# All eight experts' weights scaled and split during the diffusion steps and kept in DRAM

**Profile.** One profiled execution on the slowest core, in us unless ns is written; L12 is line 12 of the kernel. 1 busy time (PEld: TensorE's weight loads), 2 busy tenths in 40 slices (PEclk: granted clock), 3 DMA queues, 4 the chain that ended last, 5 costly groups with the idle time before them and its releaser, 6 DMA issues.

```text
span 1456.1 us, 20833 instructions
## 1 busy us (share of the span) xinstructions
PE 1318.2 (91%) x6449; PEld 712.5 (49%) x6449; DVE 661.4 (45%) x1375; ACT 436.1 (30%) x813; POOL 118.7 (8%) x183
## 2 busy tenths in 40 slices
PE   3279867999999989999999999999999999838997
PEld 2135544555555565444444444444444555416775
DVE  2379686555555422222222222222222555557676
ACT  0133364444454421111111111111112222235644
POOL 2032531000000000000000000000000000004221
PEclk9689997999999999999999999999999999959999
DMA  4310021111111110222222222222222111020000
GB/s 131 115 48 1 9 79 33 34 41 36 33 35 42 34 55 31 72 74 76 75 71 74 77 73 72 74 77 74 72 74 74 59 60 61 0 65 19 18 25 28
DMA packets 42107, 80.18 MB, mean 55 GB/s; under 512 B 2350, under 2 KB 21971, under 8 KB 42074
## 3 DMA queue, kind: packets, MB, share of 16 engines
q1 hardware_dynamic: 40596, 78.01, 16.1%
q10 hardware_dynamic: 1078, 1.43, 0.3%
q0 software_dynamic: 400, 0.33, 0.1%
HBM read 59.95 MB, written 19.81 MB: 55 GB/s over the span
## 4 chain that ended last, share of the span: by engine, by line
PE 78%; DVE 7%; issue 5%; ACT 4%; SPq 3%; DMA 2%; POOL 1%; DVEq 0%; ACTq 0%; POOLq 0%
PE ps L1502 46%; PE ps L1397 10%; PE ps L1413 9%; PE ps L1615 4%; ACT big L719 2%; SPq L349 2%; PE ps L1483 2%; DMA region<-in_src 1%; PE ps L1547 1%; PE ps L1597 1%; PE ps L1464 1%; PE ps L1323 1%; PE ps L1284 1%; PE ps L1289 1%; ACT big L724 1%
## 5 line engine op out<-in xcount | busy, mean ns | idle before, releaser
L1502 PE MATMUL ps<-big,region 125*128 125x512 f16 x3125 | 678.4, 379 | 0.0
L1502 PEld LDWEIGHTS ps<-big,region 125*128 125x128 fp8e4 x3125 | 305.6, 98 | 363.5
L960 DVE SCALAR_TENSOR_TENSOR region<-ps,deg,region 125x256 f32<-125x256 f32 x125 | 60.3, 482 | 376.4 <-ACT region L611 376.4
L611 ACT ACTIVATE region<-ps,deg 125x256 f32<-125x256 f32 x150 | 70.9, 473 | 444.5 <-PE ps L1502 441.3
L1397 PE MATMUL ps<-region 128*128 128x125 f16 x625 | 170.7, 405 | 10.4 <-DVE deg L980 10.4
L1413 PE MATMUL ps<-big,region 125*128 125x512 f16 x625 | 167.8, 387 | 0.0
L627 ACT ACTIVATE region<-ps 125x375 fp8e4<-125x375 f32 x200 | 118.7, 594 | 148.5 <-PE ps L1397 147.3
L938 DVE TENSOR_TENSOR region<-region 128x3072 f16<-128x3072 f16 (+1 forms) x50 | 99.8, 1998 | 73.0 <-PE ps L1397 72.3
L1397 PEld LDWEIGHTS ps<-region 128*128 128x128 f16 x625 | 87.5, 140 | 67.2 <-DVE deg L980 10.5
L1413 PEld LDWEIGHTS ps<-big,region 125*128 125x128 fp8e4 x625 | 67.5, 108 | 68.5 <-issue 1.1
L526 POOL COPY acc<-region 125x256 f32 x25 | 10.0, 400 | 1043.1 <-ACT region L688 1043.1
(11 more groups left out here) (241 smaller groups left out, 990.4 us busy)
## 6 DMA issues: line engine op xcount, KB each, us to landing
region<-counts SPq DMA_DIRECT2D x125, 390.6 KB
counts<-region SPq DMA_DIRECT2D x25, 390.6 KB
windows<-region SPq DMA_DIRECT2D x1, 3328.0 KB, 14.3
x<-in_x SPq DMA_DIRECT2D x5, 625.0 KB
term_dram<-acc SPq DMA_DIRECT2D x1, 3125.0 KB
out<-region SPq DMA_DIRECT2D x25, 125.0 KB
big<-in_e_w SPq DMA_DIRECT2D x4, 512.0 KB, 3.7
w_kv<-in_w_kv ACTq DMA_DIRECT2D x1, 512.0 KB, 3.7
```

What stands on the lines that cost most here:

```text
L611: act.activation(lo_part[:, j, :], banks(j % 3)[0:P, D:2 * D], ACT.Copy, scale=deg[0:P, bass.ds(at, 1)]).then_inc(S["low_part"], 1)
L960: dve.scalar_tensor_tensor(u_sum[:, j, :], banks(j % 3)[0:P, 0:D], deg[0:P, bass.ds(at, 1)], lo_part[:, j, :], ALU.mult, ALU.add).then_inc ...
L1502: ins = mm(banks(j % 3)[:, :], stage[0:P, j, 128 * c:128 * c + 128].bitcast(F8), u[src][:, c, :], start=(c == 0), stop=(c == T - 1))
```

**Starting point.**

| what | before |
|---|---|
| median of 3 runs, us | 1454.58 |
| the profiled execution, its own time, us | 1458.0 |
| its span in the trace, us | 1456.1 |
| mean granted TensorE clock, share of full speed | 0.957 |
| TensorE busy, us (share) | 1318.2 (91%) |
| VectorE busy, us (share) | 661.4 (45%) |
| ScalarE busy, us (share) | 436.1 (30%) |
| GpSimd busy, us (share) | 118.7 (8%) |

**Reference program.**

```python
x = x + gnn(xn, src, dst) + mix(xn)          # gnn: 6 steps of term = A @ term / i; out += term
y = layernorm(x)
logits = mean(y, axis=1) @ Wr + br           # one row, 8 experts
top_w, top_i = top_k(routing(logits), 2)
h = gelu(y @ W1[e] + b1[e])                  # (256 x 512), the two chosen e
out = sum_e top_w[e] * (h @ W2[e] + b2[e])   # (512 x 256)
x = x + layernorm(out + y) * gamma + beta
```

**Change tried.** The two chosen experts' weights are no longer scaled and split after the routing. All 16 weight matrices (8 experts, W1 and W2, a unit each of 128 x 1024 fp32) are worked on during diffusion steps 2 to 4 (`k` 1 to 3), four units in each of the first four rounds of a step. In step 2 GpSimd's queue loads each unit and VectorE finds its largest magnitudes. In the last round of step 3 TensorE turns and spreads the maxima and VectorE makes the powers of two, now one scale for each expert and matrix. In step 4 each unit is loaded again, ScalarE writes the high half, VectorE the low half, and GpSimd's queue stores both to DRAM as one fp16 block. After the routing the sync engine loads the blocks of the chosen experts; VectorE reads the chosen indices and picks their scales. The scale of the routing weight, which was multiplied into W2, is now multiplied into the hidden layer's scale. The loops over steps 2 to 5 are written out step by step on TensorE, ScalarE and VectorE. The biases of all experts are loaded once more at the start of the kernel (`b1_all`).

```diff
+        halves_dram = dram("halves_dram", (2, NX, 128, 2 * KC * FF), F16)
...
+        b1_all = sb("b1_all", [128, NX * FM]).rearrange("p (e m) -> p e m", e=NX)
...
-        w1e = big[:, o1:o1 + 2 * KC * FF].rearrange("p (e k f) -> p e k f", e=2, k=KC)
-        w2e = big[:, o1 + 2 * KC * FF:o1 + 2 * KC * FF + 2 * FM * D].rearrange("p (e m f) -> p e m f", e=2, m=FM)
+        w1_at = big[:, o1:o1 + 2 * KC * FF]
+        w2_at = big[:, o1 + 2 * KC * FF:o1 + 4 * KC * FF]
+        w1_hi, w1_lo = (w1_at.bitcast(F16).rearrange("p (e a k f) -> p a e k f", e=2, a=2, k=KC)[:, h] for h in range(2))
+        w2_hi, w2_lo = (w2_at.bitcast(F16).rearrange("p (e a m f) -> p a e m f", e=2, a=2, m=FM)[:, h] for h in range(2))
...
+            for h in range(2):
+                sp.wait_ge(unit_out[h], 16 * NX)
+            for h, (to, w_sem) in enumerate(((w1_at, w1_in), (w2_at, w2_in))):
+                for e, x in enumerate(chosen):
+                    part = to[:, e * KC * FF:(e + 1) * KC * FF].bitcast(F16)
+                    sp.dma_start(part, halves_dram[h, bass.ds(x, 1), :, :].rearrange("o p f -> p (o f)")).then_inc(w_sem[e], 16)
+                    if h == 0:
+                        sp.dma_start(b1e[:, e, :], a["e_b1"][bass.ds(x, 1), :, :].rearrange("o p m -> p (o m)")).then_inc(w_sem[e], 16)
+                    else:
+                        sp.dma_start(b2e[:, e, :], a["e_b2"][bass.ds(x, 1), :].to_broadcast([P, D])).then_inc(w_sem[e], 16)
...
+            unit_src = (a["e_w1"], a["e_w2"])
+            def unit_load(h, e):
+                pool.dma_start(w_in_turn[h].rearrange("p (k f) -> p k f", k=KC if h == 0 else FM),
+                               unit_src[h][bass.ds(e, 1), :, :, :].rearrange("o k p f -> p (o k) f")).then_inc(unit_in[h], 16)
+            def unit_store(h, e):
+                pool.dma_start(halves_dram[h, bass.ds(e, 1), :, :].rearrange("o p f -> p (o f)"),
+                               w_halves[h].rearrange("p a f -> p (a f)")).then_inc(unit_out[h], 16)
+            pool.wait_ge(S["or_done"], T)
+            for h in range(2):
+                unit_load(h, 0)
+            with pool.Fori(1, NX) as e:
+                for h in range(2):
+                    pool.wait_ge(S["most_part"], 2 * e - 1 + h)
+                    apart(pool)
+                    unit_load(h, e)
+            for h in range(2):
+                pool.wait_ge(S["most_part"], 2 * NX - 1 + h)
+                unit_load(h, 0)
+            with pool.Fori(1, NX) as e:
+                for h in range(2):
+                    pool.wait_ge(S["low_half"], 2 * e - 1 + h)
+                    apart(pool)
+                    unit_store(h, e - 1)
+                    unit_load(h, e)
+            for h in range(2):
+                pool.wait_ge(S["low_half"], 2 * NX - 1 + h)
+                unit_store(h, NX - 1)
...
+            def act_step(k, high_of):
+                def tile(i, j):
+                    n = T * k + R * i + j
+                    low(n, R * i + j, j)
+                    high(n, R * i + j, j, (k - 1) % 2)
+                with act.Fori(0, ROUNDS - 1) as i:
+                    for j in range(R):
+                        tile(i, j)
+                        if high_of and j < 4:
+                            e, h = 2 * i + j // 2, j % 2
+                            act.wait_ge(unit_in[h], 16 * (NX + e + 1))
+                            after(act, unit_out[h], 16 * e)
+                            act.activation(w_halves[h][:, 0, :], w_in_turn[h], ACT.Copy,
+                                           scale=scales_all[:, bass.ds(2 * NX * h + e, 1)]).then_inc(S["high_part"], 1)
+                for j in range(R):
+                    tile(ROUNDS - 1, j)
+            act_step(1, False)
+            act_step(2, False)
+            act.wait_ge(S["scale_kept"], 2)
+            act_step(3, True)
+            act_step(4, False)
+            for h in range(2):
+                act.wait_ge(unit_out[h], 16 * NX)
...
-                act.activation(w1_hi[:, e, :, :], w1e[:, e, :, :], ACT.Copy, scale=scale3[:, 0:1]).then_inc(S["halves_high"], 1)
+                act.wait_ge(w1_in[e], 32)
...
-                            act.wait_ge(S["w2_scaled"], b + 1)
-                            act.activation(w2_hi[:, b, :, :], w2e[:, b, :, :], ACT.Copy).then_inc(S["halves_high"], 1)
...
+            def dve_step(k, unit):
+                def tile(i, j):
+                    new_term(T * k + R * i + j, R * i + j, j, k, (k - 1) % 2)
+                with dve.Fori(0, ROUNDS - 1) as i:
+                    for j in range(R):
+                        tile(i, j)
+                        if unit and j < 4:
+                            unit(2 * i + j // 2, j % 2)
+                for j in range(R):
+                    tile(ROUNDS - 1, j)
+            def unit_most(e, h):
+                dve.wait_ge(unit_in[h], 16 * e + 16)
+                dve.tensor_reduce(most[:, 2 * h, bass.ds(e, 1)], w_in_turn[h], AX.X, ALU.max,
+                                  apply_absolute_value=True).then_inc(S["most_part"], 1)
+            def unit_low(e, h):
+                dve.wait_ge(S["high_part"], 2 * e + h + 1)
+                dve.scalar_tensor_tensor(w_halves[h][:, 1, :], w_in_turn[h], scales_all[:, bass.ds(2 * NX * h + e, 1)],
+                                         w_halves[h][:, 0, :], ALU.mult, ALU.subtract).then_inc(S["low_half"], 1)
+            dve_step(1, unit_most)
+            dve.wait_ge(S["most_part"], 2 * NX)
+            link(dve.tensor_reduce(most[:, 3, :], b1_all, AX.X, ALU.max, apply_absolute_value=True))
+            dve.scalar_tensor_tensor(most[:, 1, :], most[:, 0, :], 256.0, most[:, 3, :],
+                                     ALU.mult, ALU.add).then_inc(S["maxima_ready"], 1)
+            with dve.Fori(0, ROUNDS - 1) as i:
+                for j in range(R):
+                    new_term(2 * T + R * i + j, R * i + j, j, 2, 1)
+            top, inv = top_col[:, 0:1], top_col[:, 1:2]
+            n_top = 3 * NX
+            for j in range(R):
+                if j == 1:
+                    dve.wait_ge(S["scales_turned"], 1)
+                    link(dve.tensor_reduce(top, banks(5)[0:n_top, 0:128], AX.X, ALU.max))
+                    link(dve.tensor_scalar(top, top, TINY, None, ALU.max))
+                    link(dve.tensor_scalar(top.bitcast(I32), top.bitcast(I32), 0x7F800000, None, ALU.bitwise_and))
+                    link(dve.reciprocal(inv, top))
+                    link(dve.tensor_scalar(top_col[:, 2:2 + n_top], ident[0:n_top, 0:n_top], inv, 2.0 ** 13, ALU.mult, ALU.mult))
+                    dve.tensor_scalar(top_col[:, 2 + n_top:2 + 2 * n_top], ident[0:n_top, 0:n_top], top, 2.0 ** -13,
+                                      ALU.mult, ALU.mult).then_inc(S["maxima_ready"], 1)
+                if j == R - 1:
+                    dve.wait_ge(S["scales_turned"], 2)
+                    dve.tensor_copy(scales_all[:, :], banks(5)[:, 128:128 + 2 * n_top]).then_inc(S["scale_kept"], 1)
+                    dve.wait_ge(S["scale_kept"], 2)
+                new_term(2 * T + T - R + j, T - R + j, j, 2, 1)
+            dve_step(3, unit_low)
+            dve_step(4, None)
+            for h in range(2):
+                dve.wait_ge(unit_out[h], 16 * NX)
...
-            for e in range(2):
-                link(dve.tensor_reduce(biggest[:, 4 + e:5 + e], w1e[:, e, :, :], AX.XY, ALU.max, apply_absolute_value=True))
-            link(dve.tensor_reduce(biggest[:, 3:4], b1e, AX.XY, ALU.max, apply_absolute_value=True))
-            link(dve.tensor_tensor(biggest[:, 0:1], biggest[:, 4:5], biggest[:, 5:6], ALU.max))
-            dve.scalar_tensor_tensor(biggest[:, 1:2], biggest[:, 0:1], 256.0, biggest[:, 3:4],
-                                     ALU.mult, ALU.add).then_inc(S["maxima_ready"], 1)
-            scales(0, 2, 0, 1)
...
-                dve.scalar_tensor_tensor(w1_lo[:, e, :, :], w1e[:, e, :, :], scale3[:, 0:1], w1_hi[:, e, :, :],
-                                         ALU.mult, ALU.subtract).then_inc(S["halves_low"], 1)
...
-                link(dve.tensor_reduce(biggest[:, 6 + e:7 + e], w2e[:, e, :, :], AX.XY, ALU.max, apply_absolute_value=True))
+            chosen = [dve.value_load(small_i[0:1, 2 + e:3 + e], min_val=0, max_val=NX - 1) for e in range(2)]
+            unscales = scales_all[:, 3 * NX:6 * NX].rearrange("p (a e) -> p a e", a=3)
+            for e, x in enumerate(chosen):
+                link(dve.tensor_copy(pick[:, e, :], unscales[:, :, bass.ds(x, 1)].rearrange("p a o -> p (a o)")))
+            dve.tensor_scalar(gelu_scale, pick[:, :, 0], 1.0 / Y_SCALE, None, ALU.mult).then_inc(S["scale3_ready"], 1)
+            link(dve.tensor_tensor(inv_q, pick[:, :, 1], pick[:, :, 2], ALU.mult))
+            link(dve.tensor_reduce(out_scale[:, 0:1], inv_q, AX.X, ALU.max))
+            link(dve.reciprocal(out_scale[:, 1:2], out_scale[:, 0:1]))
+            dve.scalar_tensor_tensor(hid_scale, topw, out_scale[:, 1:2], pick[:, :, 2],
```

(104 more changed lines are left out.)

7 lines of the change are left out of this document (removed).

**Forecast.** The prediction took a serial chain after the routing and TensorE alone during the diffusion steps as the bounds. Its sum was 1454.6 - 8.6 - 3.5 + 1 = 1443.5 us, likely between 1439 and 1449.5 us.

**Outcome.** Run time went down by 0.73%.

The changed kernel takes 1443.71 us (median of 5 runs, 1441.22 to 1445.46) against 1453.25 us for the kernel before in the same session; the ratio is 0.9927 (95% interval 0.9909 to 0.9944).

What follows compares the result with a forecast made beforehand.

Steps and rivals of the forecast that it cites:

- W1, forecast 8.6 us: After the routing: blocks land at about 1289.7 and the first expert product starts there, not at 1298.33; gain 8.6 us.
- W2, forecast 3.5 us: After the first expert product: the second starts an estimated 18 us later instead of 21.4 us; gain about 3.5 us.
- The new work hidden, forecast 1 us: In steps `k`=1 and `k`=3: one unit per tile should hide; TensorE's transposition and small product add about 1 us.
- The DMA rival, forecast 1465 us: In `k`=3 about 230 GB/s; late transfers, 64 us of ScalarE waits, a third reaching TensorE: about 1465 us; chance slower 0.06.
- The rest of the tail unchanged: After the start of the second expert product: the rest of the tail stays, with no gain or cost.

**Why the prediction was right in its sum, and where its account fell short.**

The forecast was 1443.5 us, within 1439 to 1449.5 us, and the kernel took 1443.71 us. That the two agree to 0.2 us is luck: the forecast took 11.1 us off 1454.58 us, and the kernel took 9.5 us off the 1453.25 us that the kernel before needed in the same session. In a second session it took off 11.1 us.

**The main cause.** After the routing, the kernel waited for the weights to land, for their largest magnitudes, for the scale products through TensorE, and for the split, one after the other, before the first expert product; a second round of maxima, scale products and splitting, for W2, stood ahead of the product with W2. With the scales and halves made ahead, the long run of products with W2 starts 21.6 us after the first expert transfer is issued instead of 33.9 us. These 12.3 us on the path are the gain; the medians fell by 9.5 us in one session and 11.1 us in another. The slower clock at the start of the expert products has no part in it: both kernels begin the expert products at half clock and lose an estimated 2.8 and 2.9 us by it (granted 0.50 for 5.6 us before; 0.50 for 3.5 us and 0.65 for 3.3 us after).

**W1, forecast 8.6 us.** The step was: the blocks of halves land as soon as the fp32 weights did, and the first product starts there. From the issue to the first product it was 12.52 us and is 3.98 us, so 8.5 us. The scales of the chosen experts, which VectorE now only picks, were ready before the landing, as the step said.

**W2, forecast 3.5 us.** The step was: without the W2 halves to wait for, the product with W2 starts an estimated 18 us after the first product, for which no working was given. This distance fell from 21.38 to 17.63 us, so 3.75 us.

**The new work hidden, forecast 1 us.** The step was: the loads, maxima, splits and stores of all sixteen matrices hide under TensorE in the diffusion steps, and only a transposition and a small product cost time. With the new work in the steps but the old preparation after the routing, the kernel took 1455.82 us against 1455.84 us. From the first product of the second diffusion step to the product with the routing weights the changed trace is 0.56 us longer, so the two scale products cost about half of the 1 us allowed.

**The DMA rival, forecast 1465 us.** It was: transfers arrive late and hold ScalarE 2 us beyond its spare time for each of 16 units in both the step with the maxima and the splitting step, and a third of that reaches TensorE. In the step with the maxima ScalarE has no work on the units, and VectorE, which has it, waited for none. In the splitting step the first half happened: with a DMA share of 0.55, ScalarE waited for eight units, 13.3 us in all. The second half didn't happen, but the margin was small: the longest of these waits was 2.2 us, and with it ScalarE still had 0.40 us to spare ahead of its next tile, of 2.7 us where the unit was in time. TensorE stayed busy for 134.0 of 134 us.

**The rest of the tail unchanged.** This step missed by 1.8 us in the traces: from the start of the product with W2 to the end it was 136.4 us and is 134.6 us. In the kernel before, the second expert round ran at a granted clock of 0.69 and 0.74 from 1337 to 1343 us, after TensorE had been idle for 2.2 us. The kernel with the new work but the old preparation had full clock there and took 134.8 us, so this belongs to the execution and not to the change. The execution traced before took 1458.0 us by its own time, more than any of the five timed ones, so the 13.6 us between the two traces are 2.5 to 4.1 us more than the medians show.

**What the account got wrong is that each part has its gain by itself.** It took 8.6 us for W1 and 3.5 us for W2 and added them. Each was right as a distance on the path, and so was their sum, but they are not what each half of the change is worth. With W1 prepared late again the kernel took 8.8 us more than the changed one, as the account says. With W2 prepared late again it took 9.2 us more, where the account gives 3.5 us. Each half alone brings the kernel before, of 1455.84 us in that session, only to 1453.5 and 1453.9 us, about 2 us of the 11 us. The reason is that the W1 chain had hidden the landing of W2: with only W1 taken from DRAM as halves, the first product came 8.6 us sooner, but W2 was there only 7.2 us after its issue, and its maxima and scale products kept TensorE standing for 5.3 us behind the third product, where it had been 1.8 us. TensorE then came back at half clock (granted 0.50 for 4.1 us), and the way from the first to the W2 product grew from 21.4 to 26.2 us. With these maxima and scale products taken out as well, and only the W2 split left late, the kernel took 1445.21 us. The Trainium skill, page "TensorE: Matmul & The Clock Gate", section "HAM oscillation — how this bites in real kernels", describes such a pattern, a wait for data that is paid again in slow matmuls behind it; this trace agrees, with 0.85 us busy in 5.4 us and then the clock at 0.50.

**What the account also left out.** It put the W1 and W2 work in one term each. With only the scales found ahead, and the split of both matrices left after the routing, the kernel took 1444.70 us, ratio 0.9935 (0.9913 to 0.9957), against 0.9921 for the full change in its own session. About 10 of the 12.3 us are the maxima and scale chains; storing the halves, with 8.4 MB stored and 8.4 MB loaded again, adds 2.3 us on the path and nothing that these times can show. Whether more runs would show 2 us was not tried.

**What to carry to other kernels.**

Sum the whole chain to the point where the path is again bound as before, and don't sell its terms one by one: take each term away alone, on paper at least, and ask what it had been hiding. Of a data-dependent preparation, move first what makes an in-order engine wait (here reductions whose result goes through TensorE, 10 of 12.3 us). The elementwise work that runs between other work was worth 2.3 us here, and doing it for eight candidates to use two needs a better reason. Work in another engine's idle time cost nothing here while its latest arrival, and not the sum of its waits, stayed under the spare time of one tile (2.2 us against 2.7 us); what happens beyond was not tried.

**What the runs showed of the hardware.**

Transfers issued by GpSimd and by the sync engine ran together at up to 304 GB/s in single slices of the splitting step without one stall of TensorE. The same 512 KB took 3.5 us to land after the routing, 4.5 us beside the count tiles in the step that finds the maxima, and 8.5 us (all medians) in the splitting step, where a store of 512 KB is issued ahead of each load on the same queue.

Whether a short gap in TensorE's work is followed by time at half clock differs from one trace to the next. In the kernel before, 2.23 us idle were followed by a granted clock of 0.69 and 0.74 (the third number from the right):

```profile
1337.00:1340.00 3.00, 2.39 (x11) 1.18 (x12) 1.77 (x2) 2.85 (x4) 2.37 (x4) 0.69 0.26 81
1340.00:1343.00 3.00, 3.00 (x18) 1.49 (x17) 1.56 (x3) 2.09 (x4) 0.00 (x0) 0.74 0.00 0
```

In the changed kernel 2.07 us idle at the same place were followed by 1.00. With the W2 split left late and its scale stored, idle times of 1.26 and 0.81 us around the first W2 matmuls were followed by 0.50 for 3 us; with only the scales found ahead the same two gaps were followed by 1.00. So 1.5 us of difference between two traces may be nothing but this.
